# Softplus of the third layer taken by whole graphs, its max(x, 0) added to the rows from the bank, and the last layer begun three steps later

## What was changed

Abs stays where it was, for each half graph. VectorE then adds max(v, 0) from the bank straight to `x` (step MAIN + 10). Both Exp of a graph stand together at MAIN + 13, both Ln at MAIN + 14, and both additions of the logarithms to `x` at MAIN + 15. LAG_C goes from MAIN + 12 to MAIN + 15, and D_START with it from 39 to 42. One small table (`c_iotat`) is loaded under a shared semaphore instead of its own.

```diff
-        LAG_C = MAIN + 12
+        LAG_C = MAIN + 15
         D_START = LAG_C + 1
...
-            if (t := tile(MAIN + 11)) and t.n % HALF == 0:
+            if (t := tile(MAIN + 10)) and t.n % HALF == 0:
                 half = t.n // HALF
-                h = half % 2
-                dve.wait_ge(c_ln, half + 1)
-                V.scalar_tensor_tensor(soft[:, h], ps[:, C_O0 + h], 0.0, soft[:, h], ALU.max, ALU.add).then_inc(c_sp, 1)
-            if (t := tile(MAIN + 12)) and t.n % HALF == 0:
-                half = t.n // HALF
-                dve.wait_ge(c_sp, half + 1)
+                dve.wait_ge(c_abs, half + 1)
                 xg = x[:, t.n:t.n + HALF, :].rearrange("p t d -> p (t d)")
-                V.tensor_tensor(xg, xg, soft[:, half % 2], ALU.add).then_inc(c_x, 1)
+                V.scalar_tensor_tensor(xg, ps[:, C_O0 + half % 2], 0.0, xg, ALU.max, ALU.add).then_inc(c_sp, 1)
+            if (t := tile(MAIN + 15)) and t.n % TB == 0:
+                for h in range(2):
+                    n = t.n + h * HALF
+                    dve.wait_ge(c_ln, n // HALF + 1)
+                    dve.wait_ge(c_sp, n // HALF + 1)
+                    xg = x[:, n:n + HALF, :].rearrange("p t d -> p (t d)")
+                    V.tensor_tensor(xg, xg, soft[:, h], ALU.add).then_inc(c_x, 1)
...
-                S.activation(soft[:, h], ps[:, C_O0 + h], ACT.Abs).then_inc(c_exp, 1)
-                act.wait_ge(c_exp, 2 * half + 1)
-                S.activation(soft[:, h], soft[:, h], ACT.Exp, scale=-1.0).then_inc(c_exp, 1)
-            if (t := tile(MAIN + 10)) and t.n % HALF == 0:
-                half = t.n // HALF
-                act.wait_ge(c_exp, 2 * half + 2)
-                S.activation(soft[:, half % 2], soft[:, half % 2], ACT.Ln, bias=1.0).then_inc(c_ln, 1)
+                S.activation(soft[:, h], ps[:, C_O0 + h], ACT.Abs).then_inc(c_abs, 1)
+            if (t := tile(MAIN + 13)) and t.n % TB == 0:
+                act.wait_ge(c_abs, halves_of(t.g) + 2)
+                for h in range(2):
+                    S.activation(soft[:, h], soft[:, h], ACT.Exp, scale=-1.0).then_inc(c_exp, 1)
+            if (t := tile(MAIN + 14)) and t.n % TB == 0:
+                act.wait_ge(c_exp, halves_of(t.g) + 2)
+                for h in range(2):
+                    S.activation(soft[:, h], soft[:, h], ACT.Ln, bias=1.0).then_inc(c_ln, 1)
```

More of the change, by code:

```diff
@@ L262, in build @@
         c_pre = sem("c_pre")
+        c_abs = sem("c_abs")
         c_exp = sem("c_exp")
@@ L283, in build @@
         d_x = sem("d_x")
-        r_iota = sem("r_iota")
         r_padded = [sem(f"r_padded{q}") for q in range(PH)]
@@ L401, in build @@
             (gcol[:, 0:2], "gcol"), (ew_f.rearrange("p e h -> p (e h)"), "ew1"), (eb1[:], "eb1"),
-            (rw_f[:, 0, :], "rw"), (rb[:].rearrange("p t e -> p (t e)"), "rb"),
+            (rw_f[:, 0, :], "rw"), (iota_t[0:1], "c_iotat"), (rb[:].rearrange("p t e -> p (t e)"), "rb"),
         ]
@@ L607, in route_table_dve @@
             ov, pt = over[0:1, 0:n], part[0:1, 0:n]
-            if q == 0:
-                dve.wait_ge(r_iota, 16)
             link(dve, V.tensor_tensor(ov, it.unsqueeze(2).to_broadcast([1, n, E]),
@@ L1316, in _ @@
                 sp.dma_start(dst, in_ap[name]).then_inc(s_const1, 16)
-            sp.dma_start(iota_t[0:1], in_ap["c_iotat"]).then_inc(r_iota, 16)
             for g in range(2, B):
```

## What the kernel has to compute

```python
def _L1_gnn_ref(x, adj, gamma, beta, W_self, W_neigh):
    ...                                   # xn: normed rows; L = I - s_out * adj * s_in
    neighbor = jnp.einsum('bij,bjf->bif', L, xn)
    pre = xn @ W_self + neighbor @ W_neigh
    return jax.nn.softplus(pre)

def _L1_ffn_ref(x, route_id, ...):        # one of 16 experts for each tile of 128 rows
    h = relu(x @ Wi.T + bi)
    for l in range(2):
        h = relu(shared(h) + expert(h) + h)
    return h @ Wo.T + bo

x = x + _L0_gnn_ref(_layernorm(x), adj, ...)
x = x + _L0_ffn_ref(_layernorm(x), ...)
x = x + _L1_gnn_ref(_layernorm(x), adj, ...)
x = x + _L1_ffn_ref(_layernorm(x), ...)
```

## Baseline

| what | value |
| --- | --- |
| median of 3 runs | 903.16 us (901.54 to 903.33) |
| the profiled execution's own time | 900.1 us |
| its span | 898.2 us |
| mean granted clock of TensorE | 0.973 of full |
| busy: PE, DVE, ACT, POOL | 795.1, 636.8, 558.7, 502.2 us |
| PE share of the chain that ended last | 55% |

### Profiler output for the unedited kernel

How to read it: one execution, slowest core, us unless ns; L and a number is a source line. 1 busy time by engine, 2 the same in 40 slices (tenths; PEclk the granted TensorE clock), 3 DMA queues, 4 the chain that set the end, 5 groups by cost and what they waited for, 6 DMA issues and landing times.

```text
span 898.2 us, 22491 instructions
## 1 busy us (share of the span) xinstructions
PE 795.1 (89%) x6665; PEld 653.4 (73%) x6665; DVE 636.8 (71%) x2253; ACT 558.7 (62%) x1232; POOL 502.2 (56%) x696
## 2 busy tenths in 40 slices
PE   1899998999889996888989875899999999999987
PEld 1788887788778885656666653477888888788886
DVE  4558888878888776896678994568777675445653
ACT  1547765777667775656676641467666767666674
POOL 1324787888768778486057777777676322111220
PEclk9888999999999999999999997989999999999999
DMA  8740525053327214787888859856777666533453
GB/s 352 315 188 2 227 79 207 31 217 109 135 110 232 78 34 133 218 267 231 247 235 247 252 164 329 290 196 217 245 259 266 233 240 226 163 119 118 125 171 129
DMA packets 107322, 171.40 MB, mean 191 GB/s; under 512 B 10788, under 2 KB 73828, under 8 KB 105668
## 3 DMA queue, kind: packets, MB, share of 16 engines
q1 hardware_dynamic: 99012, 153.18, 50.2%
q0 software_dynamic: 8192, 16.79, 5.9%
HBM read 134.51 MB, written 29.39 MB: 182 GB/s over the span
## 4 chain that ended last, share of the span: by engine, by line
PE 55%; POOL 14%; DVE 12%; issue 9%; DMA 4%; SPq 3%; ACT 2%; DVEq 1%; ACTq 0%; POOLq 0%
PE ps L1273 11%; PE ps L1171 9%; PE ps L1561 6%; POOL expert_rows L535 4%; POOL work L998 4%; PE ps L793 4%; PE ps L809 3%; PE ps L1583 3%; PE ps L1263 3%; PE ps L1286 3%; PE ps L1571 3%; DMA x<-in_x 2%; PE ps L1577 1%; PE ps L781 1%; POOL work L1482 1%
## 5 line engine op out<-in xcount | busy, mean ns | idle before, releaser
L998 POOL DMA_INDIRECT work<-expert_out,work x128 | 137.2, 1072 | 41.5 <-issue 34.4
L535 POOL DMA_INDIRECT expert_rows<-work x128 | 135.1, 1055 | 42.2 <-issue 29.0
L1561 PE MATMUL ps<-work,adjT 128*128 128x129 f32 x1024 | 133.5, 285 | 13.2 <-DVE work L1369 13.2
L1171 PE MATMUL ps<-adjT,work 128*128 128x512 f32 x256 | 127.1, 622 | 14.0 <-DVE work L1039 14.0
L1273 PE MATMUL ps<-tables,espace 128*128 128x128 f32 x1024 | 132.9, 276 | 3.1 <-ACT tables L1254 2.1
L1561 PEld LDWEIGHTS ps<-work,adjT 128*128 128x128 f32 x1024 | 124.3, 198 | 13.2 <-issue 13.2
L1273 PEld LDWEIGHTS ps<-tables,espace 128*128 128x128 f32 x1024 | 124.5, 192 | 4.0 <-issue 2.7
L1236 POOL TENSOR_SCALAR work<-work 128x1 f32<-128x1 f32 x64 | 16.8, 263 | 151.3 <-DVE work L1223 101.6
L1254 ACT ACTIVATE tables<-ps,btab 128x128 f32<-128x128 f32 x256 | 79.2, 365 | 21.5 <-issue 13.3
L821 ACT ACTIVATE adjT<-ps,eb 128x512 f32<-128x512 f32 x92 | 58.2, 683 | 53.2 <-PE ps L793 38.8
L1219 DVE TENSOR_TENSOR espace<-espace,ws 128x512 f32<-128x512 f32 x128 | 82.0, 681 | 9.5 <-DMA espace<-in_wr 9.5
(11 more groups left out here) (192 smaller groups left out, 1772.2 us busy)
## 6 DMA issues: line engine op xcount, KB each, us to landing
adjT<-in_adjT SPq DMA_DIRECT2D x65, 512.0 KB, 5.0
espace<-in_wr SPq DMA_DIRECT2D x64, 512.0 KB, 4.2
adjT<-in_adjT SPq DMA_DIRECT2D x7, 4096.0 KB, 14.2
adjT<-expert_rows SPq DMA_DIRECT2D x46, 256.0 KB
expert_out<-work SPq DMA_DIRECT2D x46, 256.0 KB, 3.4
work<-espace SPq DMA_DIRECT2D x46, 128.0 KB, 3.0
expert_rows<-work SPq DMA_DIRECT2D x18, 256.0 KB, 2.9
espace<-s_out_rows SPq DMA_DIRECT2D x8, 512.0 KB, 5.6
```

What stands on the lines that cost most here:

```text
L535: G.indirect_dma_start(xs_rows, bass.IndirectOffsetOnAxis(slot[:, ring, k, i:i + 1], 0), zhl[:, ring, i, :], None).then_inc(r_scat[phase(t ...
L998: G.indirect_dma_start(yg[:, par, i, k, :], None, y_rows[q], bass.IndirectOffsetOnAxis(places[:, par, i, k:k + 1], 0)).then_inc(c_gath[par ...
L1171: mm = M.matmul(agg, xsC[:, par, m], adjT[:, slot_of(t.g), h * HALF:(h + 1) * HALF, m * P:(m + 1) * P], start=(m == 0), stop=(m == TB - 1))
L1561: mm = M.matmul(ps[:, t.s % 2, 0:D + 1], adjT[:, p, i, m * P:(m + 1) * P], xn[:, p * TB + m, :], start=(m == 0), stop=(m == TB - 1))
```

## Measured

New time over old: 1.0042, so close to no change.

| | before | after |
| --- | --- | --- |
| median | 902.15 us (20 runs) | 905.53 us (20 runs) |
| ratio to before, 95% interval | | 1.0042 (1.0026 to 1.0058) |
| the profiled execution's own time | 900.1 us | 903.75 us |
| its span | 898.2 us | 901.9 us |
| ACT busy | 558.7 us | 538.1 us |

What follows compares the result with a forecast made beforehand. The prediction took the matrix engine (TensorE) as the bound through most of the loop of C and D. Its sum was 903.2 - 1.2 - 1 = 901.0 us, plus 0.4 put back: 901.4 us, range 897.5 to 906.

Steps and rivals of the forecast that it cites:

- The step that failed: Loop of C and D: 20.5 us of ScalarE table loads go, nearly all under a full matrix engine and worth nothing.
- TensorE bounds the middle of the loop: Through most of the loop of C and D: the matrix engine is busy for all of 20 us, ScalarE for 14.26.
- Three steps of D moved to the end at no cost: End of the loop: three more steps without C, matrix engine full from 870 to 880 us, so work moves at no cost.
- About 1 us won at the start of D: Start of D: matrix engine busy 5.12 of 10 us, three more steps run without D; 1 us won.
- The two additions of the first graph: Start of D: both additions of C's first graph stand in VectorE's way; counted within the 1 us won there.
- C's third graph did pass sooner: Start of D: C's third graph passes before D's first tile; counted within the 1 us won there.
- 1.2 us won around the last softplus: From 840 to 870 us: idle holes of 5.2 us become 4 us, with two table loads instead of four.
- The 0.4 us put back for a store among D's steps: Steps of D alone: a store of results falls where weight loads have little room; 0.4 us added.
- The way named to the slower side: Start: C runs dry without D, three fills of about 1.2 us lost, second slow-clock stretch; 907 us. Slower by over 0.2%: 0.24.

## Looking back

### Why the prediction was wrong: ScalarE had the time on average, but not at the steps where the pairs stand

Forecast was 901.4 us, from 903.2; measured were 905.5 us against 902.2 for the kernel before, a ratio of 1.0042. **The main cause of the slowdown is that the exponentials and the logarithms go in pairs.** With max(x, 0) added from the bank, D three steps later and the small table under the shared semaphore as in the change, but Exp and Ln by half graphs again, the kernel took 898.91 us, a ratio of 0.9962 (0.9935 to 0.9989). The pairs so cost about 0.8%, and the rest of the change had won about 0.4%.

**The step that failed** was the one that said of the 20.5 us of removed table loads that nearly all lie under a full TensorE and are worth nothing. As to the loads that go, it was right. But for the middle of the loop it took the change in ScalarE for a removal only, and put nothing against it; the operations of both halves in one burst it counted at the end alone. The change also puts two exponentials into one step and two logarithms into the next, and what decides there is not ScalarE's share of 14.26 in 20 us but when, in that one step, it gets to the operation that TensorE needs. A step takes 5.06 us. A table load and a pair take 1.28 + 1.15 = 2.4 us, and behind the pair of Exp stands the copy of C's transposes, for whose bank TensorE waits. Before, with one Exp there, TensorE stood 0.3 us at that place in the whole loop; after, 3.8 us in 5 waits. The mean hid it: ScalarE was busy for 130.8 of the 200 us from 620 on before and for 116.1 after, while TensorE's idle time in them rose from 0.31 to 2.55 us. The rows that would have told it are the timeline of one step before the change, where the copy ends at 699.16 us and TensorE's transpose starts at 699.30. The same 0.14 us lies between them in the kernel after, where TensorE waits for the copy: there was no room for a second exponential of 0.52 us.

Four kernels more bear on it. A third exponential behind each pair, read by nobody, made each of the four waits for the copy in the same 200 us longer by 0.51 to 0.53 us and raised TensorE's idle time there from 2.55 to 4.63 us. This shows that what stands ahead of the copy sets the wait. With the pair of Exp moved behind the copy, the waits for the copy went, but TensorE stood 7.4 us in 7 waits for VectorE, which itself waited for the logarithms: ratio 1.0034 (1.0017 to 1.0050). With both pairs, and the start of D, two steps later it was idle for 6.25 of the 200 us: ratio 1.0090 (1.0059 to 1.0121). With the lag of D alone, softplus by half graphs, it was idle for 0.00 us: ratio 0.9982 (0.9958 to 1.0006).

**TensorE bounds the middle of the loop**: right, and it is why its smallest hole is paid in full. The four waits in these 200 us are 0.64 us long on average, and a graph takes 42.36 us there instead of 41.73.

**Three steps of D moved to the end at no cost**: right. A step of D alone takes 2.90 us, so 8.7 us move. With the later D alone, and in the kernel without the pairs, C's last transposes start 240.9 and 241.0 us after its first aggregation, instead of 250.9 us. That is 10.0 us sooner: the moved work and about 1.3 us besides.

**About 1 us won at the start of D** (the forecast had 1): right in size, but only without the pairs. Of those 1.3 us one hole of 0.26 us lies in the middle, and so some 1.0 us at the start (an estimate from the same starts). The later D brings it. With the pairs C's last transposes start 244.5 us after its first aggregation, 6.5 us sooner, less than the 8.7 us moved. The two additions of the first graph did stand in VectorE's way, as the forecast allowed for, and behind the logarithms at that. VectorE waits 1.10 us for them and adds for 1.29 us ahead of the scaling (L1037) that TensorE waits for; before, it was D's small GpSimd operations that held it (L1238, 2.08 us). First the kernel before, then the kernel after:

```profile
582.01 0.35 DVE L1227 TENSOR_SCALAR espace<-x,work 128x128 f32<-128x128 f32 x1 [2.08 <-POOL work L1238]
```

```profile
580.62 1.29 DVE L1049 TENSOR_TENSOR x<-x,work 128x512 f32<-128x512 f32 x2 [1.10 <-ACT work L1144]
...
583.96 0.68 DVE L1037 TENSOR_TENSOR work<-ps,espace 128x512 f32<-128x512 f32 x1
```

TensorE's wait there is 3.26 us with the pairs, and 2.46 us both before the change and without the pairs. C's third graph did pass sooner, as the forecast supposed: its aggregation started 51.8 us after C's first one (584.78 - 532.98) instead of 55.5 us (585.21 - 529.75).

**1.2 us won around the last softplus**: right in direction, too small in size. The waits of TensorE from 820 us on fell by 2.5 us, from 7.7 us (3.0 + 2.1 + 1.6 + 1.0) to 5.2 us (2.3 + 1.5 + 1.0 + 0.4). The reason given for it, fewer loads, is not what the runs show. With the later D alone, and all the loads, they were 5.8 us (3.0 + 1.6 + 1.2), and without the pairs, with all the loads too, 4.2 us (1.9 + 1.8 + 0.5): even here the pairs cost 1 us net. The 0.4 us put back for a store among D's steps did not show; TensorE's wait behind the scaling of the expert weights, which waits for their transfer, fell from 1.0 to 0.4 us.

**The way named to the slower side**, a C that runs dry at the start while D is not there to fill in, at 907 us, was not what happened: with the later D alone nothing was lost.

By the Trainium skill (ScalarE: Activation LUTs, What ACT_TABLE_LOAD costs) a load takes about 1283 ns whatever the set; each of the loads here took 1283 ns. The same section of the Trainium skill adds a drain of about 1380 ns to a switch; in this trace there is none to see. The operation ahead of a load ends at 692.25 us, the load starts at 692.27, and its exponential at 693.56. The Trainium skill (ScalarE: Activation LUTs, Rules for kernel authors) advises, for several transcendental functions, "Group by table-set; do all of one set before switching". That lowers ScalarE's busy time here, 558.7 to 538.1 us, and the kernel got slower by it.

**What stays open.** In the profiled pair the loop from C's first aggregation to the end is longer by only 0.4 us (368.5 to 368.9), and by 4.8 us against the kernel without the pairs (364.1). The medians give 3.4 and about 7 us. The difference of some 2 to 3 us lies ahead of the loop, or in executions other than the profiled ones. In eight traces C's first aggregation starts between 529.75 and 533.95 us, in the kernel before the earliest; it starts at 530.3 us in a kernel with the shared semaphore and at 533.95 in one without. With the shared semaphore alone the ratio was 1.0010 (0.9994 to 1.0025), which neither shows nor excludes a small part in it. No kernel paired the exponentials without the logarithms, so the 7 us are not divided between the two pairs; in the changed kernel every wait of TensorE in the 200 us in the middle stands behind the pair of exponentials. And the idle time there orders the kernels only roughly: with the pair behind the copy it was 4.04 us, more than the 2.55 of the change, at a ratio that is not higher.

### What to carry to other kernels

Before work is batched on an engine that has time to spare, look at the timeline of the one step in which the batch will stand: what comes behind it in that engine's order, who waits for that, and how many tenths of a microsecond are left. A short gap between the producer's end and the consumer's start need not be room: here it was 0.14 us both with and without a wait. A batch that saves fixed costs on an engine off the bound can lengthen the stretch for which it is held, and the bounding engine pays for that; moving the batch elsewhere only changed who waited. Test the parts of a change by themselves: here the lag and the direct addition together were worth about 0.4% (0.1 to 0.7), hidden behind pairs that cost about 0.8%.

### What the runs showed of the hardware

A wait of TensorE may cost more than its length. In the kernel after, the four matmuls that followed a wait of 9.67 us took 3.75 us and those that followed 3.26 us took 3.63 us, where four take 1.88 us at the full granted clock (2.4 GHz); after waits of 0.43 and 1.52 us they took 1.96 us. The granted clock of the stretches from 560 to 570 and 580 to 590 us was 0.78 and 0.83 of full, and 3.75 us is twice 1.88 us, as at the lower of the clock's two levels, 1.2 GHz. The short holes of the pairs, 0.5 to 1.2 us, cost no clock: it stayed at 1.00 from 590 us to 900.
